# Attention stacks picked in the projections, tables loaded later, and new instruction lists at the layers' ends

**Profiler page.** The page is one execution under the profiler, slowest core; times in us unless marked ns, Lnnn a source line. Parts: engine busy times, 40 slices in busy tenths (PEclk is TensorE's granted clock), DMA queues, the critical chain, the costliest instruction groups (busy, mean ns, idle before and its releaser), DMA issues.

```text
span 692.3 us, 11183 instructions; the slowest of 8 cores (681.1 to 692.3 us)
## 1 busy us (share of the span) xinstructions
PE 566.0 (82%) x3918; PEld 361.2 (52%) x3918; DVE 450.4 (65%) x1059; ACT 386.0 (56%) x856; POOL 259.4 (37%) x350
## 2 busy tenths in 40 slices
PE   1766899989999996579997777778989999667797
PEld 1531233333333333357675665566867767545587
DVE  4426989988999517387888744423578889634332
ACT  1230078877888872147775655633366676663432
POOL 4005402440000000136775423654456677615335
PEclk9985589998999999799998868989999999998999
DMA  7067873570000051000003020000040000100000
GB/s 196 13 193 217 117 98 123 78 169 2 2 2 3 11 147 61 9 0 5 5 5 127 5 73 5 3 2 1 1 133 5 6 6 7 66 2 4 5 30 32
DMA packets 33948, 34.05 MB, mean 49 GB/s; under 512 B 13386, under 2 KB 27747, under 8 KB 33892
## 3 DMA queue, kind: packets, MB, share of 16 engines
q1 hardware_dynamic: 33042, 32.29, 18.8%
q10 hardware_dynamic: 850, 1.05, 0.7%
HBM read 24.81 MB, written 7.34 MB: 46 GB/s over the span
## 4 chain that ended last, share of the span: by engine, by line
PE 26%; DVE 10%; ACT 7%; issue 6%; POOL 5%; DMA 4%; DVEq 0%; ACTq 0%; POOLq 0%; SPq 0%
PE la_bank L1506 6%; PE la_bank L1410 6%; PE la_bank L1524 4%; DMA la_hs<-x_rows 4%; PE la_bank L1456 2%; PE la_bank L1467 2%; POOL la_rt L1819 2%; PE la_bank L1479 2%; ACT la_sq L1671 1%; DVE la_qa L1973 1%; ACT la_pr L1642 1%; PE la_bank L1442 1%; DVE la_sm L1925 1%; POOL la_pn L1808 1%; PE la_bank L1490 1%
## 5 line engine op out<-in xcount | busy, mean ns | idle before, releaser
L950 DVE TENSOR_REDUCE fa_mx<-fa_pR 128x2 f32<-128x1024 f32 x128 | 154.6, 1224 | 20.2 <-PE fa_pR L782 18.7
L932 ACT ACTIVATE fa_P<-fa_pS 128x512 f32<-128x512 f32 x256 | 139.3, 597 | 41.5 <-PE fa_pS L812 34.6
L1808 POOL TENSOR_TENSOR la_pn<-la_pr,la_ri 128x512 f32<-128x512 f32 (+1 forms) x64 | 81.4, 1277 | 84.6 <-DVE la_ri L1934 80.3
L1410 PE MATMUL la_bank<-lw_wqkv,la_xT 128*128 128x512 f32 x288 | 81.4, 423 | 16.5 <-DVE la_xT L1963 13.2
L829 PE MATMUL fa_pO<-fa_P,fa_V 128*32 128x256 f32 x1024 | 83.7, 400 | 2.5 <-ACT fa_OT L914 1.9
L1642 ACT ACTIVATE la_pr<-la_sm,la_mn 128x256 f32<-128x256 f32 (+1 forms) x128 | 62.2, 488 | 36.5 <-DVE la_mn L1925 19.1
L1506 PE MATMUL la_bank<-la_hT,lw_w 128*128 128x512 f32 x264 | 71.3, 425 | 13.7 <-DVE la_hT L2020 6.5
L1410 PEld LDWEIGHTS la_bank<-lw_wqkv,la_xT 128*128 128x128 f32 x288 | 53.5, 198 | 31.3 <-DVE la_xT L1963 16.1
L1506 PEld LDWEIGHTS la_bank<-la_hT,lw_w 128*128 128x128 f32 x264 | 52.3, 204 | 28.0 <-DVE la_uF L2012 7.2
L1456 PE MATMUL la_bank<-ident,la_pn 128*128 128x128 f32 x240 | 40.6, 291 | 16.3 <-POOL la_pn L1808 9.9
L1652 ACT COPY la_pT<-la_bank 128x512 f32<-128x512 f32 (+1 forms) x64 | 35.8, 559 | 30.6 <-PE la_bank L1456 30.6
(11 more groups left out here) (202 smaller groups left out, 1033.1 us busy)
## 6 DMA issues: line engine op xcount, KB each, us to landing
parts_d<-pj_parts SPq DMA_DIRECT2D x8, 512.0 KB, 5.3
lw_stage<-in_L_ffn_wqkv SPq DMA_DIRECT2D x2, 1536.0 KB, 8.0
lw_stage<-in_L_ffn_w SPq DMA_DIRECT2D x4, 640.0 KB
lw_trig<-in_trig SPq DMA_DIRECT2D x2, 1024.0 KB, 8.2
fa_K<-parts_d SPq DMA_DIRECT2D x12, 128.0 KB, 4.5
fa_Q<-parts_d SPq DMA_DIRECT2D x12, 128.0 KB, 7.3
lw_stage<-in_L_ffn_w SPq DMA_DIRECT2D x2, 682.0 KB
pj_x<-in_L_attn_x SPq DMA_DIRECT2D x2, 512.0 KB, 10.0
```

The lines of the kernel that those rows point to most:

```text
L932: nc.scalar.activation(Pr[:, t % 2, h, :], pS[:, i % T, :], ACT.Exp).then_inc(exped.sem, 1)
L950: nc.vector.tensor_reduce(mx[:, half, :, a, q, kh], row_slot(("row", j)), AX.X, ALU.max).then_inc(row_free, 1)
L1410: last = nc.tensor.matmul(to, x_part(n, x, k), wqkv[:, y, k, j * INNER:(j + 1) * INNER], start=(i == 0), stop=(i == len(products) - 1))
L1808: nc.gpsimd.tensor_tensor(pn[:, hp % 2, :, lo:], pr[:, hp % 2, :, lo:], inv, ALU.mult).then_inc(s["weighted"].sem, 1)
```

**Starting point.**

| what | value |
|---|---|
| time, median of 3 runs | 695.46 us (693.18 to 702.61) |
| time of the profiled execution | 694.12 us |
| its span on core 0, the slowest (others 681.1 to 691.2) | 692.3 us |
| TensorE busy | 566.0 us (82%) |
| VectorE busy | 450.4 us (65%) |
| ScalarE busy | 386.0 us (56%) |
| GpSimd busy | 259.4 us (37%) |
| row maxima on VectorE, 128 of 1224 ns | 154.6 us, from 57.1 to 231.1 us |
| masks on VectorE, 128 of 402 ns | 44.6 us |
| end of the second layer, 596 to 657 us | TensorE busy 42.25 us of 61 |

**Reference program.**

```python
mod = (silu(c) @ wmod).reshape(6, 256)          # sa, ca, ga, sb, cb, gb
h = layernorm(x) * (1 + ca) + sa
q, k, v = h @ wq.T, h @ wk_a.T @ wk_b.T, h @ wv_a.T @ wv_b.T    # 16 heads of 16
x = x + guard(ga) * (softmax(rope(q) @ rope(k).T / 4) @ v) @ wo.T   # full, 1024 x 1024 per head
h = layernorm(x) * (1 + cb) + sb
y = h
for l in range(2):                              # 8 heads of 64, windows of 128
    q, k, v = split(shift_token(y) @ wqkv[l], 3)
    q, k = rotary_xpos(l2norm(q) * qs[l], l2norm(k) * ks[l])
    y = y + local_attention(q, k, v) @ wo[l]    # own and previous window, softmax
    t = layernorm(shift_token(y)) * lg[l] + lb[l]
    a, g = split(t @ w1[l] + b1[l], 2)          # 682 each
    y = y + (a * gelu(g)) @ w2[l] + b2[l]
return x + guard(gb) * y
```

**Change tried.** In the projections, GpSimd builds a selection matrix `pick` from the identity; TensorE multiplies the high and low parts by it, and VectorE and ScalarE copy the products to the first group's stacks (the keys' spare rows get a one from `pad`). The loads of the first group from memory go, and its values are copied by GpSimd. The modulation rows are computed at the end of the projections, no longer between the attention's first row scores. The set-up is reordered: the second chunk's layer norm comes ahead of the rotation of wq, and wq and wo are turned later.

In the attention the tables of the layers are loaded behind unit 5, formerly unit 2.

In the layers q is no longer multiplied by its inverse norm: it is rotated straight from PSUM, and the inverse norm is the masks' scale. The products of a projection are ordered so that those of the high part come first. `up` is cut into its two halves, `down` into its blocks, `split_h` into two with the full-precision h now made on VectorE (`h_full`), and the stages at a layer's end are written out as one list per engine.

```diff
-    ATTENTION_AT, TABLES_AT, ROWS_AT, SPLIT_FROM = 1, 2, 3, 1
+    ATTENTION_AT, TABLES_AT, ROWS_AT, SPLIT_FROM = 1, 5, 3, 1
...
-                    if n < NC - 1:
-                        sp.wait_ge(fg.ones, PADS)
-                        for which, stack in (("q", fg.q), ("k", fg.k)):
-                            sp.wait_ge(stored[which].sems[n % 2], stored[which].upto(n))
-                            load_stack(sp, parts_d, which, stack, 0, 0, fg.early_in, slice(n * CH, (n + 1) * CH))
...
+                def pick_heads(n, qk, to):
+                    if n == 0 and qk == 0:
+                        pe.wait_ge(picks_made, 1 + 2 * len(Q_PARTS))
+                    pe.wait_ge(lows.sem, lows.upto(n, qk + 1))
+                    for a in range(GH // 2):
+                        for part in range(2):
+                            last = nc.tensor.matmul(to[:, a, :], pick[:, qk, a, part, :],
+                                                    parts[:, n % 2, qk, part, 0, :],
+                                                    start=(part == 0), stop=(part == 1))
+                    last.then_inc(picked.sem, 1)
...
+                pe.wait_ge(stack_out.sem, stack_out.upto(NC - 2))
+                pick_heads(NC - 1, 0, pH)
+                pick_heads(NC - 1, 1, pQ)
+                pe.wait_ge(fg.rows_in, 16)
+                pe.wait_ge(v_ready.sem, v_ready.upto(NC - 1))
+                for quarter in range(4):
+                    cols = slice(quarter % 2 * D, (quarter % 2 + 1) * D)
+                    for k in range(KT):
+                        last = nc.tensor.matmul(pL[0:B, quarter // 2, cols], w.cT[:, k, :],
+                                                w.wmod[:, k, quarter * D:(quarter + 1) * D],
+                                                start=(k == 0), stop=(k == KT - 1))
+                    last.then_inc(rows_done, 1)
...
-                            in1=mask[:, lo:], scale=1.0, scalar=MASKED, op0=ALU.add, op1=ALU.min,
+                            in1=mask[:, lo:], scale=rn[:, n % 2, h:h + 1], scalar=MASKED, op0=ALU.add, op1=ALU.min,
...
-                    products = [(k, x, y) for k in range(KT) for x, y in SPLIT_PRODUCTS]
+                    products = [(k, x, y) for x, y in ((0, 0), (0, 1), (1, 0)) for k in range(KT)]
                     for i, (k, x, y) in enumerate(products):
+                        if j == 2 and (x, k) == (1, 0):
+                            pe.wait_ge(s["xT_ready"].sem, s["xT_ready"].upto(n))
...
-                    iteration(layer, NW, first=(lambda: turn_h(one),))
-                    up(one, 0)
-                    iteration(layer, NW + 1, between=ups(one, (1, 2)))
-                    iteration(layer, NW + 2, first=ups(one, (3,)))
-                    for step in ups(one, range(4, HB)):
-                        step()
+                    scores(six, 0)
+                    values(five, 1)
+                    turn_h(one)
+                    scores(six, 1)
+                    project_out(five)
...
+                    scores(seven, 0)
+                    values(six, 1)
+                    scores(seven, 1)
+                    project_out(six)
+                    turn_p(seven, 0)
+                    turn_p(seven, 1)
+                    values(seven, 0)
+                    up(one, 1, 1)
+                    turn_p(seven, 2)
+                    up(one, 1, 0)
+                    turn_p(seven, 3)
+                    up(one, 2, 1)
+                    up(one, 2, 0)
+                    values(seven, 1)
+                    up(one, 3, 1)
+                    up(one, 3, 0)
+                    project_out(seven)
+                    up(one, 4, 1)
+                    up(one, 4, 0)
+                    up(one, 5, 1)
...
+                        down(one, 3)
+                        turn_h(two)
+                        down(one, 4)
...
```

More of the change, by code:

```diff
@@ L315, in store, with parts_out @@
                 def store(n, p):
-                    for qk in range(2):
+                    def parts_out(qk):
                         sp.wait_ge(lows.sem, lows.upto(n, qk + 1))
@@ L389, in rotate @@
                     nc.vector.tensor_tensor(dst[:, :, :, 1], pa, pb, ALU.add).then_inc(vector_made, 1)
+                dve.wait_ge(c_in, 16 * 2)
+                for e in range(2):
+                    own = slice(e * 64 + SROWS, (e + 1) * 64)
+                    nc.vector.tensor_reduce(pads[:, e:e + 1], ident[:, own], AX.X, ALU.add).then_inc(steps, 1)
+                count[0] = 2
+                dve.wait_ge(steps, 2)
+                link(nc.vector.tensor_tensor(pad[:], pads[:, 0:1], pads[:, 1:2], ALU.add))
                 dve.wait_ge(scalar_made, C_EXPED)
@@ L1497, in up @@
                         pe.wait_ge(lw.ff_low[n // NC], lw.PIECES)
-                    for half, to, done, freed in ((1, pG, "gated", "gelu"), (0, pA, "lifted", "mixed")):
-                        if half == 0 and j == HB - 1:
-                            continue
-                        if j > 0:
-                            pe.wait_ge(f[freed].sem, f[freed].upto(n, j))
-                        part = half if j < HB - 1 else 0
-                        products = [(k, x, y) for k in range(KT) for x, y in SPLIT_PRODUCTS]
-                        for i, (k, x, y) in enumerate(products):
-                            last = nc.tensor.matmul(to, w1[:, x, k, part, j * P:(j + 1) * P], hT[:, y, k, :],
-                                                    start=(i == 0), stop=(i == len(products) - 1))
-                        last.then_inc(f[done].sem, 1)
@@ L1531, in iteration @@
-                def iteration(layer, i, first=(), between=()):
+                    else:
+                        pe.wait_ge(f[freed].sem, f[freed].upto(n, j))
+                    part = half if j < HB - 1 else 0
+                    products = [(k, x, y) for x, y in ((0, 0), (1, 0), (0, 1)) for k in range(KT)]
+                    for i, (k, x, y) in enumerate(products):
+                        if j == 0 and (y, k) == (1, 0):
+                            pe.wait_ge(f["h_split"].sem, f["h_split"].upto(n))
+                        last = nc.tensor.matmul(to, w1[:, x, k, part, j * P:(j + 1) * P], hT[:, y, k, :],
+                                                start=(i == 0), stop=(i == len(products) - 1))
@@ new lines, in up, with down @@
+                    last.then_inc(f[done].sem, 1)
+                def down(n, j):
+                    if j == 0:
+                        if n % NC == 0:
+                            pe.wait_ge(s["o_ready"].sem, s["o_ready"].upto(n // NC * NW + NW - 1))
+                            pe.wait_ge(s["pT_ready"].sem, s["pT_ready"].upto(n // NC * NW + NW - 1))
+                        else:
+                            pe.wait_ge(f["summed"].sem, f["summed"].upto(n - 1))
+                    pe.wait_ge(f["u_split"].sem, f["u_split"].upto(n, j + 1))
+                    products = SPLIT_PRODUCTS if j < HB - 1 else STACKED_PRODUCTS
+                    for t in range(CT):
+                        for i, (x, y) in enumerate(products):
+                            last = nc.tensor.matmul(pF[:, t, :], u(x, j)[:, t * P:(t + 1) * P], w2[:, y, j, :],
+                                                    start=(j == 0 and i == 0 and t % 2 == 0),
+                                                    stop=(j == HB - 1 and i == len(products) - 1 and t % 2 == 1))
+                        if n == LAST_CHUNK and j == HB - 1 and t == CT // 2 - 1:
+                            last.then_inc(half_done, 1)
+                    if j == HB - 1:
+                        last.then_inc(f["y_done"].sem, 1)
@@ L1543, in iteration @@
                         scores(att, 1)
-                    for step in first:
-                        step()
                     if end is not None:
@@ L1583, in _ @@
-                    if layer < LAST_LAYER:
-                        down(one, between=lambda: turn_h(two))
-                        up(two, 0)
-                        pe.wait_ge(lw.wa_low[layer + 1], 2 * KT)
-                        iteration(layer + 1, 0)
-                        up(two, 1)
-                        iteration(layer + 1, 1, first=ups(two, (2,)), between=ups(two, (3, 4)))
-                        up(two, HB - 1)
-                    else:
-                        down(one, between=lambda: turn_h(two))
-                        for step in ups(two, range(HB)):
-                            step()
@@ L1595, in _ @@
-                    down(two)
+                    scores(six, 0)
[3 more added lines that the diff above has]
+                    project_out(five)
+                    turn_p(six, 0)
+                    turn_p(six, 1)
+                    up(one, 0, 1)
+                    values(six, 0)
+                    up(one, 0, 0)
+                    turn_p(six, 2)
+                    turn_qk(seven, 0, None)
+                    turn_qk(seven, 1, None)
@@ L1767, in _ @@
                     one, two = layer * NC, layer * NC + 1
```

(203 more changed lines are left out.)

489 lines of the change are left out of this document (294 added, 195 removed).

**Effect.** New time over old: 0.932, so faster.

The kernel after takes 645.97 us (median of 4 runs, 644.52 to 649.01) against 694.32 us for the kernel before (its median with a fourth run): ratio 0.932, 95% interval 0.927 to 0.937, or 47 us less. One of the four runs of the kernel before, 702.61 us, fell into a slower state of the chip, and all ratios here use fast runs alone. The profiled execution took 646.18 us.

What follows compares the result with a forecast made beforehand. Bounds differed by place: TensorE waits and the reload at the attention's start, VectorE's maxima behind the tables, TensorE idle at the layers' ends. Sum 4 + 4 + 7 + 6 + 1.5, about 22 us, so 673 us, range 655 to 690.

Steps and rivals of the forecast that it cites:

- the places: The three places where the change was said to act: start of the attention, tables, layers' ends.
- should recover about a third: 7 us here and ... 6 more: Layers' ends: new interleaving and split wait on h recover about a third of TensorE's idle time, 7 and 6 us.
- the clock of 0.76: TensorE's granted clock in the first of two stretches around the first layer's end, beside idle times of 9 and 12 us.
- The full iterations: Full iterations in the layers: keys alone awaiting Newton steps and projections starting on the high part may add 1 to 2 us.
- The earlier start: Start of the attention: row scores about 4 us earlier, most of it kept as the maxima keep VectorE nearly full.
- The 16 picks and 8 modulation products: Start of the attention: added work now ahead of it, about 0.5 us each, set against the gain.
- The tables: Attention, 150 to 175 us: tables issued ahead of the next unit's maxima; behind unit 5, about 4 us back.
- The way to the other side: Layers' windows: 128 masks each 0.2 us dearer add up to 26 us on VectorE; about 712 us if lists gain nothing.

**Why the prediction was wrong.**

The prediction was 673 us, range 655 to 690; measured were 645.97 us. The direction and the places were right, the gain was more than twice the forecast 22 us. In this section, too, a difference in microseconds is one of ratios to the kernel before, times 694.3 us, unless it is said to be read from the traces.

**Main cause.** The layers' ends. With four pieces of the new lists put back (the second chunk's transposes behind one down block, the first chunk's h late, the fourth tile's statistics early, the first gelu ahead of the last window's exponentials) the kernel took 667.85 us, so these four alone are worth 22.0 of the 47 us. The largest by itself is the first: with only those transposes put back the kernel took 654.40 us, 8.8 us more.

**The step that failed** was "should recover about a third: 7 us here and ... 6 more". Over equal work, from the last window's first transposes to the next layer's first ones, or to the end of the kernel, the two ends became 16.8 and 14.1 us shorter on the slowest cores of the traces, 31 us where 13 were forecast (16.7 and 14.2 us by the median core). Two things were missed in it.

- The idle time was counted over 75 us only; the whole first end lasts 98 us with 24.8 us of idle time, and 10.8 us of that went, nearly half. The largest piece could have been read from the order of the work: one down block stood ahead of the second chunk's transposes and five more behind, while TensorE waited 5.1 us for that chunk's layer norm (kernel before, core 0, start and length in us):

```profile
450.71 1.60 PE L1524 MATMUL la_bank<-lw_w,la_u 128*128 128x256 f32 x12
457.41 1.97 PE L1490 MATMUL la_bank<-ident,la_sq 128*128 128x128 f32 x8 [5.10 <-ACT la_sq L1671]
```

- Idle time was priced once. Behind that wait TensorE ran at a lower granted clock: with the transposes put back, the eight of them took 1.97 us at a clock of 0.50 behind a wait of 5.04 us, and in the new kernel 1.09 us at 1.00 behind one of 0.87 us. Over the whole ends the busy time of the same matmuls fell by 6.0 and 4.8 us, besides the idle time, as the granted clock rose from 0.84 to 0.92 and from 0.93 to 0.95. The prediction named the clock of 0.76 and gave it no term in the sum.

**Function tables, missing from the sum.** The old order ran the first gelu ahead of the last window's exponentials, and ScalarE loaded a table three times at each end; the new one loads one. With the gelu alone put back the kernel took 648.37 us, 3.5 us more; the intervals of the two ratios overlap, but the median span of the eight cores, 644.9 against 638.7 us over all runs, lies higher in every run. Since this edit also delays the exponentials, it doesn't tell how much of the loss is the loads themselves. The Trainium skill, "ScalarE: Activation LUTs", section "What ACT_TABLE_LOAD costs", gives 1283 ns for the load and 1380 ns of drain for a switch; the trace agrees on the first (1.28 us). The second load of the first layer's end, in the kernel before (core 7):

```profile
409.12 0.59 ACT L1660 CAST la_oT<-la_bank 128x512 fp32r<-128x512 f32 x1 [2.81 <-PE la_bank L1467]
409.72 1.28 ACT L1642 ACT_TABLE_LOAD   x1
411.02 0.51 ACT L1642 ACTIVATE la_pr<-la_sm,la_mn 128x256 f32<-128x256 f32 x1
```

The copy ends at 409.71 us, the load runs from 409.72 to 411.00 and the exponential starts at 411.02, so no drain shows there, and the measurement decides.

**The full iterations, "1 to 2 us".** The sign was right and the size wrong: the kernel before with the new full iterations alone took 686.42 us, 7.7 us less. The reasons given were half right. The projection that starts on the high part saves its 0.60 us wait; the keys' own wait for the Newton steps was not what held an iteration up, as in the steady iterations looked at VectorE reached that scaling after the steps had ended (steps done at 338.6 us, scaling from 340.3 us). By the traces the rest is GpSimd, which finishes the attention weights sooner where it also splits the layer's weight matrices: TensorE waited 1.05 us for them before and 0.43 us after. That share has no run of its own.

**The earlier start, "about 4 us".** Right in mechanism, 6.1 us by the median of the cores, read from the traces. The 16 picks and 8 modulation products were priced at about 0.5 us each, 12 us in all, and took 8.9 on the slowest core: the picks run in 1.2 to 1.5 us per four, and the modulation rows in 3.6 us for all of them.

**The tables, "about 4 us".** The stretch of the row maxima is 4.3 us shorter by the median of the cores, and none of it is lost behind unit 5. The forecast was read from one core, and before, the longest wait of the row maxima while the tables came in was 6.4 us on core 4 and 0.3 us on core 7. So that the size came out by the median is in part luck. How much of it is the tables and how much the absent reload was not separated.

**The way to the other side** was dearer masks. They did become dearer, 463 against 402 ns, a third of the 0.2 us feared; VectorE's total stayed at 449 us, since one scaling of 1024 elements became one of 512 (10.8 us in all instead of 19.3).

**What to carry to other kernels.**

Price a wait of TensorE in a lightly loaded stretch twice: the idle time, and the matmuls behind it where the granted clock fell, which the windows of the profile show as busy time (here 10.8 and 6.0 us of the first end's 16.8). In in-order lists, look first for independent work that stands just behind a long wait, and move it in front; here three down blocks, at each of two layers' ends, were worth 8.8 us. Count the switches of ScalarE's functions along its list, since two function families that alternate pay a load each time, 1.28 us here. And where single pieces are worth a few microseconds, look at the median core beside the slowest: the ratios of three of the four pieces overlapped with the new kernel's, while the median spans set all of them apart.

**What was not expected of the hardware.**

Operations of GpSimd and of VectorE that both read SBUF hold each other up. In one iteration before (core 7):

```profile
330.18 1.20 DVE L1991 TENSOR_TENSOR la_qa<-la_qa,lw_trig 128x1024 f32<-128x1024 f32 x1
...
330.33 1.94 POOL L1808 TENSOR_TENSOR la_pn<-la_pr,la_ri 128x512 f32<-128x512 f32 x1 [1.03 <-DVE la_ri L1934]
...
331.41 1.95 DVE L1997 TENSOR_TENSOR la_qn<-la_qa,la_qb 128x1024 f32<-128x1024 f32 x1
...
333.51 1.04 POOL L1808 TENSOR_TENSOR la_pn<-la_pr,la_ri 128x512 f32<-128x512 f32 x1 [1.24 <-DVE la_ri L1934]
```

The same weighing takes 1.04 us further down and 1.94 us beside VectorE's two operations, of which the first, begun before it, keeps its 1.20 us, and the second ends about 1.1 us after the weighing does. The Trainium skill, "SBUF — State Buffer", section "SBUF: two separate sides", says that the two engines share a port pair which one instruction, GpSimd's or a VectorE one with two inputs in SBUF, holds to its end; the trace agrees. In the new kernel, whose q is rotated from PSUM, the weighing's mean fell from 1277 to 1101 ns, and in the kernel before with the new full iterations alone it was 1088 ns, so the fall comes with these iterations.
